# A graph layer in float32: six sections turned in place, 60 of 78 tiles split, the last 16 columns as one product

## The edit

The columns are cut into six sections of 13 tiles (78 tiles) and 16 columns that are left. A section is loaded into one of four slots and turned in place by VectorE; there is no `adjT`. Whole products and the split read the slot, and a slot is loaded again once its low parts are written, its whole products are done and its "D" part is turned out. 60 tiles are split, in 20 groups ("P": low part on GpSimd, 16 groups; "D": turned into PSUM, low part on VectorE, 4 groups, used in the section after); 18 are whole ("W"). There are four buffers of high parts and two of low parts. The 16 left columns are split within one tile (high, low and high again in three partition quarters) and take one float32r product. x and out are moved with four rows to a partition, and ScalarE, not VectorE, does the scaling of the normalisation.

```diff
-SECTION = 26
-PIECE = 9
 PART = 3
-RAWS = 3
-SPLITS = 3
-TURNS = 6
-ON_VECTOR = (3, 9, 15)
+X = 4
+WIDTH = 13
+SECTIONS = 6
+SLOTS = 4
+HIGHS = 4
+LOWS = 2
+ORDER = [
+    [("P", 0, 3), ("W", 9, 11), ("P", 3, 6), ("W", 11, 13), ("P", 6, 9)],
+    [("P", 0, 3), ("W", 9, 11), ("P", 3, 6), ("W", 11, 13)],
+    [("P", 0, 3), ("D", 6, 9), ("P", 3, 6), ("W", 12, 13), ("P", 9, 12)],
+    [("P", 0, 3), ("W", 9, 11), ("D", 6, 9), ("P", 3, 6), ("W", 11, 13)],
+    [("P", 0, 3), ("D", 6, 9), ("P", 3, 6), ("W", 12, 13), ("P", 9, 12)],
+    [("P", 0, 3), ("W", 9, 11), ("D", 6, 9), ("P", 3, 6), ("W", 11, 13), ("P", 6, 9)],
+]
...
+        raw = [sb(f"raw{s}", [P, G, STRIDE]) for s in range(SLOTS)]
+        high = [sb(f"high{s}", [P, PART, G, Q], FP32R) for s in range(HIGHS)]
+        low = [sb(f"low{s}", [P, PART, G, Q], FP32R) for s in range(LOWS)]
...
+        def load_section(eng, row, rows, k, par, quarters):
+            for q in quarters:
+                col = k * COLS + q * STRIDE
+                eng.dma_start(raw[slot_of(k, par)][Q * q:Q * (q + 1), 0:rows // Q, :],
+                              adj[bass.ds(row, rows), col:col + STRIDE].rearrange("(g i) c -> i g c", i=Q)
+                              ).then_inc(raw_loaded[slot_of(k, par)], 16)
...
+                        sp.dma_start(xy[par][0:rows // X, :, :],
+                                     x[bass.ds(row, rows), :].rearrange("(p t) f -> p t f", t=X)).then_inc(x_loaded[par], 16)
...
+            def low_parts(row, rows, n, par):
+                g = rows // Q
+                for s in ON_POOL:
+                    _, _, k, b = SPLIT[s]
+                    pool.wait_ge(high_done, n * NS + s + 1)
+                    wait(pool, split_used, n * NS + s + 1 - LOWS)
+                    nc.gpsimd.tensor_tensor(low[s % LOWS][:, :, 0:g, :], part_of(slot_of(k, par), b, b + PART, g),
+                                            high[s % HIGHS][:, :, 0:g, :].bitcast(FP32), ALU.subtract
+                                            ).then_inc(low_by_pool, 1)
...
+                    for kind, lo, hi in order:
+                        if kind == "W":
+                            wait_turn(pe, n, k, lo)
+                            for b in range(lo, hi):
+                                last = nc.tensor.matmul(total_g, h_full[:, i, :], raw[slot_of(k, par)][:, 0:g, b * Q:(b + 1) * Q],
+                                                        start=False, stop=False)
+                                i += 1
+                            last.then_inc(whole_used, 1)
+                            continue
...
+                            nc.tensor.matmul(total, h_left[:, :], left_split[:, 0:g, :].rearrange("p g i -> p (g i)"),
+                                             start=False, stop=False).then_inc(left_used, 1)
+                        pe.wait_ge(high_done, n * NS + s + 1)
+                        for b in range(PART):
+                            split_tile(h_high[:, s, b, :], high[s % HIGHS], b, first=(s == 0 and b == 0))
+                            split_tile(h_low[:, s, b, :], high[s % HIGHS], b)
+                        wait_low(pe, n, s)
+                        for b in range(PART):
+                            last = split_tile(h_high[:, s, b, :], low[s % LOWS], b, final=(s == NS - 1 and b == PART - 1))
+                        last.then_inc(split_used, 1)
...
+            def turn(k, half, rows, n, par):
+
+                g = rows // Q
+                lo, hi = TURNS[k][half]
+                dve.wait_ge(raw_loaded[slot_of(k, par)], loads_of(n, k, par))
+                tiles = part_of(slot_of(k, par), lo, hi, g)
+                nc.vector.transpose(tiles, tiles).then_inc(turned, 1)
...
+            def low_d(k, rows, n):
+
+                g = rows // Q
+                s = ON_DVE[HAS_D.index(k)]
+                dve.wait_ge(high_done, n * NS + s + 1)
+                wait(dve, split_used, n * NS + s + 1 - LOWS)
+                nc.vector.tensor_tensor(low[s % LOWS][:, :, 0:g, :], d_turn[:, :, 0:g, :],
+                                        high[s % HIGHS][:, :, 0:g, :].bitcast(FP32), ALU.subtract).then_inc(low_by_dve, 1)
```

More of the change, by code:

```diff
@@ L28 @@
 G = ROWS // Q
+X = 4
 EPS = 1e-5
-SECTION = 26
-PIECE = 9
-PART = 3
-RAWS = 3
-SPLITS = 3
-TURNS = 6
-ON_VECTOR = (3, 9, 15)
[L38 to L51, removed]
+WIDTH = 13
[3 more added lines that the diff above has]
+LOWS = 2
+PART = 3
+ORDER = [
[6 rows of a table added]
+]
 def gnn_layer(nc, x, adj, item_feat, w_item, b_item, w_user, b_user, out):
     N = adj.shape[0]
[L56 to L73, removed]
+    STRIDE = WIDTH * Q
+    COLS = NQ * STRIDE
+    MAIN = SECTIONS * COLS
+    LEFT = N - MAIN
     FULL = N // ROWS
@@ L77, in gnn_layer @@
     PAIRS = NB // 2
[L78 to L88, removed]
+    assert 0 < LEFT <= Q and NB % 2 == 0 and TAIL % X == 0 and (2 * SECTIONS) % SLOTS == 0
+    SPLIT = [(k, kind, k - 1 if kind == "D" else k, lo) for k, order in enumerate(ORDER) for kind, lo, hi in order if kind != "W"]
+    WHOLE = [(k, b) for k, order in enumerate(ORDER) for kind, lo, hi in order if kind == "W" for b in range(lo, hi)]
+    NS, NW = len(SPLIT), len(WHOLE)
+    ON_POOL = [s for s in range(NS) if SPLIT[s][1] == "P"]
+    ON_DVE = [s for s in range(NS) if SPLIT[s][1] == "D"]
+    NP, ND = len(ON_POOL), len(ON_DVE)
+    HAS_D = [SPLIT[s][2] for s in ON_DVE]
+    RUNS = [sum(kind == "W" for kind, _, _ in order) for order in ORDER]
+    NR = sum(RUNS)
+    POOL_THROUGH = [sum(SPLIT[s][2] <= k for s in ON_POOL) for k in range(SECTIONS)]
+    RUNS_THROUGH = [sum(RUNS[:k + 1]) for k in range(SECTIONS)]
+    TURNS = [((0, 6), (9, WIDTH)) if k in HAS_D else ((0, 6), (6, WIDTH)) for k in range(SECTIONS)]
+    assert NS % HIGHS == 0 and NS % LOWS == 0
+    H_GROUPS = []
+    for k in range(SECTIONS):
+        H_GROUPS += [(k, "S", s, SPLIT[s][3], PART) for s in sorted((s for s in range(NS) if SPLIT[s][2] == k), key=lambda s: SPLIT[s][3])]
+        mine = [i for i in range(NW) if WHOLE[i][0] == k]
+        H_GROUPS.append((k, "W", mine[0], WHOLE[mine[0]][1], len(mine)))
+    H_SPLIT = [g for g, group in enumerate(H_GROUPS) if group[1] == "S"]
+    NH = len(H_GROUPS)
+    H_THROUGH = [sum(group[0] <= k for group in H_GROUPS) for k in range(SECTIONS)]
+    S_THROUGH = [sum(H_GROUPS[g][0] <= k for g in H_SPLIT) for k in range(SECTIONS)]
+    CHUNKS = [(j, min(4, WIDTH - j)) for j in range(0, WIDTH, 4)]
+    NCH = len(CHUNKS)
     ctx = ExitStack()
@@ L111, in gnn_layer @@
         b_user_col = sb("b_user_col", [P, 1])
[L112 to L119, removed]
+        xy = [sb(f"xy{s}", [P, X, P]) for s in range(2)]
+        xa = sb("xa", [P, ROWS])
+        stats = sb("stats", [P, X, 6])
+        mv = sb("mv", [P, X, 2])
+        std = sb("std", [P, X])
+        rstd = sb("rstd", [P, X])
+        nbias = sb("nbias", [P, X])
         eps = sb("eps", [P, 1])
@@ L223, in load_piece, with slot_of @@
[L223 to L231 removed]
+        def slot_of(k, par):
+            return (SECTIONS * par + k) % SLOTS
@@ new lines, in loads_of, with per_pair, held, wait_slot @@
+        def loads_of(n, k, par):
+            return (n - par) * (SECTIONS * NQ * 16 // SLOTS) + ((SECTIONS * par + k) // SLOTS + 1) * (NQ * 16)
+        def per_pair(n, par):
+            return (n - par) * 8 + 16
+        def held(eng, count):
+            if not isinstance(count, int):
+                eng.compute_val(count)
+            return count
+        def wait_slot(eng, n, k):
+            if is_first(n) and k < SLOTS:
+                wait(eng, h_done, {2: H_THROUGH[4], 3: H_THROUGH[5]}.get(k, 0))
+                return
+            m, j = (n, k - SLOTS) if k >= SLOTS else (n - 1, k + SECTIONS - SLOTS)
+            lows = held(eng, m * NP + POOL_THROUGH[j])
+            wholes = held(eng, m * NR + RUNS_THROUGH[j])
+            ds = held(eng, m * ND + HAS_D.index(j) + 1) if j in HAS_D else 0
+            wait(eng, low_by_pool, lows)
+            wait(eng, whole_used, wholes)
+            wait(eng, d_turned, ds)
@@ L238, in load_block @@
             def load_block(row, rows, n, par):
[L239 to L251, removed]
+                for k in range(SECTIONS):
+                    wait_slot(sp, n, k)
+                    load_section(sp, row, rows, k, par, (0, 1))
+                    if k == 3:
+                        if is_first(n):
+                            sp.wait_ge(left_zeroed, 1)
+                        if isinstance(n, int) and n < 2:
+                            sp.wait_ge(h_low_done, NS)
+                            sp.wait_ge(h_left_low, 1)
+                        wait(sp, stored[par], (n - par) * 8)
+                        sp.dma_start(xy[par][0:rows // X, :, :],
+                                     x[bass.ds(row, rows), :].rearrange("(p t) f -> p t f", t=X)).then_inc(x_loaded[par], 16)
+                        wait(sp, left_turned, n - 1)
+                        sp.dma_start(left[Q * par:Q * (par + 1), 0:rows // Q, 0:LEFT],
```

(173 more changed lines are left out.)

336 lines of the change are left out of this document (147 added, 189 removed).

## The computation

```python
# x: (10000, 128)  adj: (10000, 10000), all float32
h = item_feat @ W_item.T + b_item
b = x @ W_user.T + b_user
y = x + relu(adj @ h + b)
out = (y - mean(y)) / sqrt(var(y) + 1e-5)      # over the last axis
```

## Baseline

| quantity | value |
|---|---|
| median of 3 runs | 1274.83 us |
| the profiled execution's own time | 1245.99 us |
| its span | 1244.1 us |
| TensorE busy | 1215.0 us (98%) |
| VectorE busy | 1050.4 us (84%) |
| GpSimd busy | 1041.7 us (84%) |
| ScalarE busy | 655.3 us (53%) |
| moved by DMA | 417.27 MB, mean 335 GB/s |

### Its profile

How to read it: one execution, slowest core, us unless ns; L and a number is a source line. 1 busy time by engine, 2 the same in 40 slices (tenths; PEclk the granted TensorE clock), 3 DMA queues, 4 the chain that set the end, 5 groups by cost and what they waited for, 6 DMA issues and landing times.

```text
span 1244.1 us, 16479 instructions
## 1 busy us (share of the span) xinstructions
PE 1215.0 (98%) x4677; PEld 843.2 (68%) x4677; DVE 1050.4 (84%) x928; ACT 655.3 (53%) x528; POOL 1041.7 (84%) x325
## 2 busy tenths in 40 slices
PE   7699999999999999999999999999999999999997
PEld 6466666666666667666666666666666666676676
DVE  3487989797988898988989898989798979898985
ACT  5445555555455555555555554545555555545553
POOL 3588889898989888888888888888889898888885
PEclk9799999999999999999999999999999999999999
DMA  9899999999999999999999999999999999999995
GB/s 218 227 335 348 345 345 359 345 351 348 344 360 332 364 340 367 334 364 332 364 336 365 336 367 329 362 345 364 330 368 336 361 338 358 347 351 346 348 262 145
DMA packets 404090, 417.27 MB, mean 335 GB/s; under 512 B 12976, under 2 KB 404064, under 8 KB 404064
## 3 DMA queue, kind: packets, MB, share of 16 engines
q1 hardware_dynamic: 207088, 210.33, 54.5%
q10 hardware_dynamic: 196976, 206.62, 52.9%
HBM read 411.78 MB, written 5.12 MB: 335 GB/s over the span
## 4 chain that ended last, share of the span: by engine, by line
PE 93%; DMA 3%; SPq 2%; DVE 1%; issue 1%; ACT 0%; DVEq 0%; ACTq 0%
PE acc L341 90%; DMA raw<-in_adj_dram 3%; SPq L220 2%; PE acc L379 1%; PE y_ps L333 1%; PE xT_ps L325 1%; PE four_banks L310 0%; DVE adjT L538 0%; DVE low L546 0%; PE four_banks L302 0%; DVE y L511 0%; ACT high L459 0%; DVE y L578 0%; DVE y_ps L557 0%; DVE h_full L511 0%
## 5 line engine op out<-in xcount | busy, mean ns | idle before, releaser
L275 POOL TENSOR_TENSOR low<-adjT,high 128x1536 fp32r<-128x1536 f32 (+1 forms) x300 | 1022.6, 3431 | 159.3 <-ACT high L459 155.7
L538 DVE STREAM_TRANSPOSE adjT<-raw 128x1536 f32<-128x1536 f32 (+1 forms) x540 | 881.4, 1678 | 156.1 <-DMA raw<-in_adj_dram 147.4
L459 ACT ACTIVATE high<-adjT 128x1536 fp32r<-128x1536 f32 (+1 forms) x360 | 525.5, 1460 | 515.9 <-PE acc L341 367.7
L341 PE MATMUL acc<-high,h_high 128*128 128x512 f32 (+1 forms) x1080 | 486.3, 451 | 0.1
L341 PE MATMUL acc<-adjT,h_full 128*128 128x512 f32 (+1 forms) x1000 | 449.9, 583 | 1.1 <-DVE adjT L538 1.1
L341 PE MATMUL acc<-high,h_low 128*128 128x512 f32 (+1 forms) x1080 | 416.6, 387 | 0.0
L341 PE MATMUL acc<-low,h_high 128*128 128x512 f32 (+1 forms) x1080 | 300.0, 386 | 2.7 <-POOL low L275 1.9
L341 PEld LDWEIGHTS acc<-adjT,h_full 128*128 128x128 f32 x1000 | 185.2, 189 | 168.5 <-issue 155.3
L341 PEld LDWEIGHTS acc<-high,h_high 128*128 128x128 f32 x1080 | 203.5, 188 | 77.1 <-issue 36.8
L341 PEld LDWEIGHTS acc<-high,h_low 128*128 128x128 f32 x1080 | 203.6, 188 | 76.3 <-issue 40.7
L341 PEld LDWEIGHTS acc<-low,h_high 128*128 128x128 f32 x1080 | 200.7, 188 | 45.3 <-POOL low L275 2.7
(11 more groups left out here) (35 smaller groups left out, 162.3 us busy)
## 6 DMA issues: line engine op xcount, KB each, us to landing
raw<-in_adj_dram ACTq DMA_DIRECT2D x247, 576.0 KB, 12.2
raw<-in_adj_dram SPq DMA_DIRECT2D x228, 576.0 KB, 10.4
raw<-in_adj_dram SPq DMA_DIRECT2D x114, 512.0 KB, 9.6
raw<-in_adj_dram ACTq DMA_DIRECT2D x95, 512.0 KB, 11.1
x_nat<-in_x_dram SPq DMA_DIRECT2D x19, 256.0 KB, 14.8
out_dram<-y ACTq DMA_DIRECT2D x19, 256.0 KB, 14.4
raw<-in_adj_dram ACTq DMA_DIRECT2D x13, 324.0 KB, 8.2
raw<-in_adj_dram SPq DMA_DIRECT2D x12, 324.0 KB, 7.5
```

The source lines that it names most:

```text
L275: nc.gpsimd.tensor_tensor(low[s % SPLITS][:, :, 0:rows // Q, :], adjT[:, t_slot(SPLIT[s], par), :, 0:rows // Q, :], high[s % SPLITS][:, :, ...
L341: return nc.tensor.matmul(total, weights, moving[:, b, 0:g, :].rearrange("p g i -> p (g i)"), start=first, stop=final)
L459: nc.scalar.activation(high[s % SPLITS][:, :, 0:rows // Q, :], adjT[:, t_slot(SPLIT[s], par), :, 0:rows // Q, :], ACT.Copy).then_inc(high_ ...
L538: nc.vector.transpose(adjT[:, t_slot(p, par), 0:hi - lo, 0:rows // Q, :], raw[k % RAWS][:, 0:rows // Q, lo * Q:hi * Q].rearrange("p g (b i ...
```

## Expected

TensorE was taken to bound the steady stretch; most of its 33 us gain was expected lost to GpSimd's waits, blocks staying about 60 us. Longer load segments took some 20 us off the 1275 us median: 1254 us, range 1215 to 1288.

## Measured

New time over old: 1.0455, so slower.

The changed kernel takes 1314.11 us (median of 4 runs, 1311.45 to 1358.8) against 1268.8 us (median of 4, one run more than in the table of the profile before, 1249.29 to 1290.98). The ratio is 1.0455, 95% interval 1.0315 to 1.0596; it compares the means of the fast runs, those within 1.5% of the fastest of their kernel, so 1358.8 us is left out of it, and 1274.83 and 1290.98 us on the other side. Its profiled execution took 1316.0 us, with a span of 1314.2 us, 70 us longer than the span before.

What follows compares the result with a forecast made beforehand.

Steps and rivals of the forecast that it cites:

- the wait on the low buffers: Two low buffers instead of three: GpSimd waits for TensorE 0.7 us four times a block; a block takes 59.5 to 61 us.
- the first stage: The stretch ahead of the first product with adj; the prediction gave no term for it, so no change in time.
- longer load segments: Loads: segments of 1,664 instead of 1,152 bytes, x and out in 2 KB, longer buffers; some 20 us off the median.
- The mechanism: After a part ahead of a "D" part GpSimd waits until TensorE has read it; TensorE stalls 2 to 3 us a block.
- strongest way to the other side: GpSimd's waits, operations at 3.5 us, make a block 62 us; loads vary as before; 1305 us; slower by over 2%: 0.16.
- The 0.7 us: GpSimd's wait until TensorE has read a low part ahead of a "D" part, four times a block.
- The saving on TensorE: Products of a block fall from 58.2 to 56.5 us; TensorE alone would gain 1.7 us a block, 33 us over 19.5 blocks.

## Review

### Why the prediction was wrong

The prediction was 1254 us, with 1288 us as the upper end and a 16% chance of slower by over 2%; the kernel took 1314.11 us, a ratio of 1.0455. Three terms of its sum failed: the wait on the low buffers was put too small, the first stage was put at nothing, and 20 us were taken off for longer load segments.

**The main cause is that GpSimd and TensorE wait for each other over two low buffers.** In the changed kernel GpSimd waited 108.8 us for TensorE in 1056 us of steady work (2.9 us before), and a block took 62.7 us instead of 60.2 us, about 46 us of the 70 us over 18 full blocks. With the loads halved and nothing else changed, the kernel still took 1313.9 us and the block 62.7 us; with a third low buffer beside that, 1240.7 us and 59.0 us. So the buffers cost 3.7 us a block. This is what the buffers cost while nothing else holds the block: with the third buffer and whole loads the kernel took 1327.25 us, at best 1300.86 us, because there another limit takes over (below).

**The mechanism was named; its size was wrong.** The prediction put a wait of GpSimd of 0.7 us at each of four groups a block, 2.8 us in all, a stall of TensorE of 2 to 3 us from it, and a block of 59.5 to 61 us. The trace has 108.8 us of GpSimd's waits in about 16.8 blocks, 84 of them: five a block, 6.5 us in all, up to 2.1 us at once. TensorE lost 3.7 us a block by them (62.7 against 59.0 us); only 2.1 us of that (34.6 us in all) is listed as idle time ahead of its passes, so the listed idle time alone would have seemed to bear the prediction out. The 0.7 us is the time in which TensorE reads a low part, and it holds only if TensorE stands ready; often it is still at the high passes, and GpSimd waits for these too. GpSimd was busy for 55.7 us a block (936.96 of 1056 us); with 6.5 us of waits for TensorE and 0.6 us for ScalarE that is the whole 62.7 us. The prediction's strongest way to the other side, GpSimd's operations at 3.5 us each and its waits in a block of 62 us, was the right account of the block: the operations took 3.48 us (55.7 us for 16).

**The saving on TensorE was right, and didn't count.** Passes of 0.23 us and whole tiles of 0.86 us gave 56.5 us of products a block, 58 us with TensorE's turns, and 59.0 us was reached, against 60.2 us before, once neither buffers nor loads held it. It was no gain as long as another wait ended last.

**The loads gave nothing back.** The prediction took 20 us off the median for longer segments, and no row that it gives bears that figure. The steady rate fell from 350 to 335 GB/s because the slower block asks for the same bytes in a longer time; with the loads halved the kernel took 1313.9 us all the same. Three of four runs came within 5 us of each other (the fourth took 1358.8 us), but around the time that the buffers set, not below it.

**The first stage was left out of the sum.** The prediction put its change at nothing, without a reason. It is 20.9 us of the 70.1 us: the first product with adj started at 71.5 us instead of 50.7 us. ScalarE issued ten feature loads from 3.8 to 19.8 us, ahead of its first copy. With these loads issued by SyncE the first product came 7.1 us earlier and the kernel took 1308.8 us; the other 14 us are left open.

**Behind the first limit stands a second.** With the third buffer and whole loads the kernel still took 1327.25 us, at best 1300.86 us. In a run of 1326.7 us it had one block of 59.0 us, then 60 to 70 us, with VectorE waiting 105.6 us for loads (11.5 us with two buffers). The same kernel with halved loads took 1240.7 us, so it is the whole loads that cost the rest. With a fifth of TensorE's work taken out (the products of high by h_low, 12.3 of 60.2 us a block), the old kernel took 1303.0 us instead of 1271.8 us, with two blocks of 58 us and then blocks of 62 to 67 us; the new one with the third buffer, treated in the same way, took 1312.75 us, at best 1274.77 us. So a saving on TensorE below 60 us a block could not have shown in full in these kernels. The Trainium skill, page "DMA: Bandwidth & Descriptors", section "Specifications", gives about 358 GB/s as the HBM limit of one core. The traces agree with it over long stretches and not over short ones: none of 476 us or more held more than 350 GB/s, single blocks of 58 us reached 357, and single slices of 32 us 391.

### What to carry to other kernels

When buffers are taken from one pool and given to another use, follow who must return a buffer before each operation of an engine that is nearly full; the wait is all that the consumer still has ahead of the read, not the read alone. An engine's operations plus its waits make a lower bound on the period, and 56 us of work had no room for 6.5 us of waits in a block that could have taken 59 us. Before saving work on the busiest engine, find the next limit with an experiment that makes that engine's work cheap: here whole loads held a block at 60 us or more, the time that the kernel before already had.

### What the runs showed of the hardware

Loads that set the pace slowed down as the run went on, and moved less than loads that TensorE paced. With TensorE busy throughout at 60.2 us a block the old layout moved 349 and 350 GB/s in its two stretches. With a part of TensorE's passes taken out it moved 357 GB/s in its first two full blocks, but 338 and then 326 GB/s over the stretches and 317 in the last full block, at the same share of the DMA engines' time (1.10, then 1.09). So each byte took longer, and the kernel became 3.4% slower (interval 1.0 to 5.9%) by doing less. The third buffer and whole loads show the same drift within a run: 339 GB/s in the first stretch and 323 in the second at a share of 1.07. What slows the packets is open.

Kernels that the two buffers or TensorE paced, with loads to spare, repeated within a few microseconds (1240.0 to 1241.4 us and 1313.48 to 1314.92 us with halved loads), as did the changed kernel with SyncE's issues (1308.01 to 1308.83 us). Those paced by their loads scattered within 20 to over 200 us. The kernel before scattered too, from 1246.9 to 1298.39 us over all its runs, although TensorE was busy throughout in the one that was traced, and the changed kernel had one run of 1358.8 us beside three from 1311.45 to 1316.0 us.
